# A 16-batch attention and expert kernel: three small products laid out anew on TensorE, with new orders

### What does this kernel compute?

```python
def _moore_penrose_pinv(x, num_iters):            # on attn2, 64x64 per head, 6 iterations
    V = x
    for _ in range(num_iters):
        KV = x @ V
        V = 0.25 * V @ (13.0*I - KV @ (15.0*I - KV @ (7.0*I - KV)))
    return V
# first attention: 16 heads of 16, q_l and k_l are means over 8 rows (64 landmarks)
attn1 = softmax(q @ k_l.T); attn2 = softmax(q_l @ k_l.T); attn3 = softmax(q_l @ k.T)
out = attn1 @ (pinv(attn2) @ (attn3 @ v))
...
x = x + attn(layernorm(x))                        # x is (16, 512, 256) f32
x = x + cross_attention(layernorm(x), ctx, mask)  # 64 keys, 16 heads
x = x + expert_ffn(layernorm(x))                  # adds hidden + 0.3 * out of one expert per batch
```

### What does the change do?

The steps of `a` become one step on two banks and four tiles; `y` takes two banks and four tiles; `x2T` becomes four transposes of 128x128, each of two neighbouring pairs, and `attn2T` changes its layout: its halves of the partitions now hold neighbouring pairs. ScalarE empties `x2T` in four activations in place of one and `a` in two pairs of activations, each over 64 partitions; VectorE empties `y` in four operations in place of two. The order tables are drawn up anew: the lags now run from 0 to 3, a list of its own is added for the beginning, and the list for the end is new.

```diff
-    return 2 if step[0] in ("f", "kx", "iT", "iZ", "jT", "jZ") else 1
+    return 2 if step[0] in ("f", "kx", "a", "y", "iT", "iZ", "jT", "jZ") else 1
...
-    return steps + LAST_STEPS
+    return FIRST_STEPS + steps + LAST_STEPS
...
# ScalarE, x2T
-                    return s.activation(attn2T[:], per_pair(tile(i, step)[:]), ACT.Copy).then_inc(act_done, 1)
+                    src = tile(i, step)[:].rearrange("p (j h c) -> p j h c", h=2, c=LM)
+                    for r in range(2):
+                        for h in range(2):
+                            last = s.activation(by_pairs(attn2T)[lanes(h), :, r], src[lanes(r), :, h], ACT.Copy)
+                    return last.then_inc(act_done, 1)
# ScalarE, a
-                    s.activation(uz[:, q, 0:LM], o[:, 0:256].rearrange("p (a b) -> p a b", a=4), ACT.Copy)
-                    return s.activation(ut[:, q, :], o[:, 256:512].rearrange("p (a b) -> p a b", a=4), ACT.Copy).then_inc(act_done, 1)
+                    o = per_pair(tile(i, ("a",), n)[:])
+                    s.activation(uz[lanes(n), :, 0:LM], o[lanes(n)], ACT.Copy)
+                    return s.activation(ut[lanes(n), :, :], o[lanes(1 - n)], ACT.Copy).then_inc(act_done, 1)
# VectorE, y
-                        last = v.tensor_scalar(y_bd[q, :, DH * h:DH * h + DH], src[q], 0.25, None, ALU.mult)
+                        src = tile(i, step, h)[:, 0:LM].rearrange("p (j d) -> p j d", d=DH)
+                        for r in range(2):
+                            last = v.tensor_scalar(by_pairs(y_bd)[lanes(h), :, r, DH * h:DH * h + DH], src[lanes(r)],
+                                                   0.25, None, ALU.mult)
# TensorE, x2T
-                    for j in range(PAIRS):
-                        for r in range(2):
-                            q = slice(64 * r, 64 * r + 64)
-                            last = mm(o[q, j * LM:(j + 1) * LM], attn2[q, j, :], ident[q, q],
-                                      start=True, stop=True)
+                    for j in range(4):
+                        last = nc.tensor.transpose(o[:, j * P:(j + 1) * P], flat(attn2[:, 2 * j:2 * j + 2, :]), ident[:])
# TensorE, a (per_head ran 8 products on the tiles (q, q))
-                    per_head(o, attn2T, attn2, LM, n)
-                    last = per_head(o[:, 256:512], attn2, attn2T, LM, n)
+                    for j in range(PAIRS):
+                        q = slice(j * LM, j * LM + LM)
+                        for r in range(2):
+                            mm(tile(i, step, r)[lanes(r), q], attn2T[lanes(r), j, :], attn2[lanes(r), j, :],
+                               start=True, stop=True)
+                            last = mm(tile(i, step, r)[lanes(1 - r), q], attn2[lanes(r), j, :], attn2T[lanes(r), j, :],
+                                      start=True, stop=True)
# TensorE, y
-                    for j in range(PAIRS):
-                        for r in range(2):
-                            q = slice(64 * r, 64 * r + 64)
-                            last = mm(o[q, j * DH:(j + 1) * DH], attn2T[q, j, :], uz[q, j, LM:LM + DH],
-                                      start=True, stop=True)
+                    for j in range(4):
+                        for h in range(2):
+                            for r in range(2):
+                                last = mm(tile(i, step, h)[lanes(r), j * DH:(j + 1) * DH], attn2T[lanes(h), 2 * j + r, :],
+                                          uz[lanes(h), 2 * j + r, LM:LM + DH], start=True, stop=True)
```

More of the change, by code:

```diff
@@ L51 @@
[L51 to L55, removed]
@@ new lines @@
+    D.logit-3 S.ew1-3 P.o1.1-2 P.o1.0-2 D.mx3.0.3-1 D.o1.1-2 P.xnTc.0-3 P.s2-1 A.xnTc.0-3 G.base-3 D.o1.0-2
+    P.w1.0-2 D.s2-1 A.e2-1 D.mx3.0.1-1 P.w1.1-2 D.w1.0-2 D.soft2-1 D.w1.1-2 D.mx3.0.2-1 D.lnB.0-2 P.h.0-3
+    P.x2T-1 D.lnB.1-2 P.h.1-3 A.h.1-3 P.h.3-3 P.h.2-3 A.h.3-3 G.xr-1 G.rsB-2 P.s3.1-1 D.v.1-1 S.ew2-3
+    A.x2T-1 A.h.2-3 S.x A.nmB-2 D.mx3.1.0-1 D.mx3.1.3-1 P.a-1 P.xnTb.1-2 D.mx3.1.2-1 G.lnB.0-2 A.h.0-3
+    P.xnTb.0-2 D.mx3.1.1-1 D.lnA D.mp3-1 A.a.0-1 A.xnTb.0-2 A.xnTb.1-2 P.y3.1-3 A.a.1-1 G.row-3 P.qx.1-2
@@ new lines @@
+    G.lnA A.qx.1-2 P.qx.0-2 D.y3.1-3 P.mT3-1 D.mT3-1 A.qx.0-2 P.sx.1-2 P.sx.0-2 D.mxx.1.2-2 D.mxx.1.3-2
+    D.mxx.0.3-2 D.mxx.1.0-2 D.mxx.0.1-2 D.mxx.0.2-2 D.mxx.1.1-2 P.y3.0-3 D.mxx.0.0-2 P.s1.0-1 D.y3.0-3
+    P.t3.0-1 D.mx1.0.0-1 D.mx1.0.1-1 A.out.1-3 A.e3.0.0-1 A.out.0-3
+"""
+FIRST = """
+    S.x@0 S.w2.2@0 D.lnA@0 S.fc@0 P.f.2@0 S.w2.3@0 S.w2.1@0 P.f.1@0 P.f.3@0 G.lnA@0 D.nmA@0 A.f.2@0
+    P.xnTa.1@0 P.xnTa.0@0 S.w2.7@0 A.f.3@0 G.xr@0 S.w2.5@0 P.fb@0 A.xnTa.1@0 A.xnTa.0@0 P.k.0@0 P.q.1@0
+    A.k.0@0 A.f.1@0 S.w2.6@0 P.k.1@0 D.lmk.0@0 P.q.0@0 P.f.7@0 A.k.1@0 S.x@1 G.cst@0 D.lmk.1@0 A.q.0@0
+    A.q.1@0 D.fb@0 P.f.6@0 A.f.7@0 A.f.6@0 G.kbd@0 D.lnA@1 D.lmq.0@0 P.s1.1@0 P.s1.0@0 D.mx1.1.0@0
+    D.mx1.1.2@0 D.mx1.0.2@0 S.w2.0@0 D.mx1.1.3@0 P.v.1@0 P.f.0@0 D.lmq.1@0 G.qbd@0 G.ksq@0 D.mx1.0.1@0
+    G.lnA@1 P.s2@0 D.mx1.1.1@0 P.f.5@0 D.s2@0 D.v.1@0 D.mx1.0.0@0 A.f.0@0 P.s3.0@0 A.e2@0 A.f.5@0 P.xnTa.0@1
+    S.w2.4@0 D.soft2@0 D.mx1.0.3@0 D.mx3.0.1@0 P.v.0@0 D.mx3.0.3@0 D.mx3.0.0@0 A.xnTa.0@1 P.s3.1@0 D.v.0@0
+    P.x2T@0 D.mx3.1.0@0 P.f.4@0 A.x2T@0 D.mx3.1.2@0 D.mx3.1.3@0 D.mp1@0 A.f.4@0 D.mx3.1.1@0 P.xnTa.1@1
+    D.mx3.0.2@0 S.cn@0 P.mT1@0 P.a@0 A.mT1@0 D.mp3@0 P.t1.0@0 P.mT3@0 A.xnTa.1@1 D.mT3@0 A.a.0@0 A.e1.0.3@0
+    S.ctx@0 A.e1.0.0@0 P.t3.0@0 P.q.0@1 A.e1.0.2@0 A.a.1@0 A.e1.0.1@0 A.e3.0.1@0 A.e3.0.3@0 P.t1.1@0
+    A.e3.0.0@0 A.e3.0.2@0 P.zT.0@0 A.q.0@1 A.e1.1.0@0 P.t3.1@0 A.e1.1.1@0 A.e1.1.2@0 P.q.1@1 A.e3.1.1@0
+    A.e3.1.0@0 A.e3.1.2@0 A.e3.1.3@0 P.zT.1@0 P.den1.0@0 A.zT.1@0 G.b7.0.0@0 G.b7.0.1@0 A.zT.0@0 P.z@0
+    P.iT.0@0 D.z@0 P.iZ.0@0 D.wb.0.0@0 P.kx.0@0 A.q.1@1 D.lmq.0@1 D.rec1.0.0@0 A.az.0.0@0 A.az.0.1@0
+    A.e1.1.3@0 D.wb.0.1@0 D.rec1.0.1@0 P.jZ.0@0 P.jT.0@0 P.k.1@1 D.lmq.1@1 D.uz.0.1@0 D.ut.0.1@0 G.b7.1.1@0
+    D.uz.0.0@0 D.ut.0.0@0 D.kx.0@0 P.iZ.1@0 G.b7.1.0@0 P.iT.1@0 A.az.1.0@0 G.qbd@1 D.wb.1.0@0 D.wb.1.1@0
+    A.k.1@1 P.k.0@1 A.az.1.1@0 P.jT.1@0 P.jZ.1@0 D.lmk.1@1 D.ut.1.0@0 A.k.0@1 D.ut.1.1@0 D.lmk.0@1
+    D.uz.1.0@0 G.b7.2.0@0 G.b7.2.1@0 P.vx@0 D.uz.1.1@0 P.s3.0@1 D.vx@0 P.iT.2@0 D.mx3.0.3@1 P.iZ.2@0
+    D.wb.2.0@0 D.wb.2.1@0 A.az.2.1@0 D.mx3.0.1@1 A.az.2.0@0 D.mx3.0.2@1 P.jT.2@0 D.ut.2.1@0 P.jZ.2@0
+    D.ut.2.0@0 G.kbd@1 P.s3.1@1 D.uz.2.0@0 G.ksq@1 D.uz.2.1@0 D.mx3.0.0@1 P.iZ.3@0 A.az.3.0@0 G.b7.3.0@0
+    D.mx3.1.0@1 G.b7.3.1@0 A.az.3.1@0 D.mx3.1.2@1 P.iT.3@0 P.den1.1@0 D.wb.3.0@0 D.wb.3.1@0 P.jT.3@0
+    D.mx3.1.1@1 P.s1.0@1 D.mx3.1.3@1 D.ut.3.0@0 D.ut.3.1@0 P.jZ.3@0 G.b7.4.0@0 D.mx1.0.0@1 P.v.1@1
+    D.mx1.0.3@1 D.uz.3.1@0 D.uz.3.0@0 G.b7.4.1@0 P.iZ.4@0 P.iT.4@0 D.mx1.0.1@1 D.rec1.1.0@0 D.wb.4.1@0
+    P.s2@1 D.wb.4.0@0 A.az.4.1@0 A.az.4.0@0 P.jT.4@0 D.mp3@1 D.mx1.0.2@1 P.jZ.4@0 P.mT3@1 D.ut.4.0@0
+    D.ut.4.1@0 D.uz.4.1@0 D.v.1@1 P.v.0@1 D.mT3@1 D.uz.4.0@0 D.v.0@1 P.t3.0@1 D.s2@1 A.e3.0.1@1 G.b7.5.1@0
+    G.b7.5.0@0 G.kxbd@0 P.iT.5@0 P.iZ.5@0 A.e3.0.0@1 A.e3.0.3@1 D.wb.5.1@0 D.wb.5.0@0 A.az.5.0@0 P.s1.1@1
+    A.az.5.1@0 D.rec1.1.1@0 D.mx1.1.0@1 P.jZ.5@0 D.uz.5.1@0 D.uz.5.0@0 A.e3.0.2@1 A.e2@1 D.mx1.1.1@1
+    P.zT.0@1 A.zT.0@1 P.y@0 D.y@0 P.t3.1@1 D.soft2@1 P.o1.0@0 P.o1.1@0 A.e3.1.3@1 A.e3.1.2@1 A.e3.1.1@1
+    A.e3.1.0@1 P.x2T@1 P.zT.1@1 A.x2T@1 A.zT.1@1 P.a@1 P.z@1 D.o1.0@0 D.o1.1@0 P.w1.1@0 D.z@1 D.mx1.1.2@1
+    A.a.1@1 D.w1.1@0 D.mx1.1.3@1 P.w1.0@0 A.a.0@1 G.b7.0.1@1 G.b7.0.0@1 P.iZ.0@1 A.az.0.0@1 P.iT.0@1
+    P.kx.1@0 A.az.0.1@1 D.w1.0@0 D.mp1@1 P.mT1@1 A.mT1@1 D.wb.0.0@1 G.xr@1 D.wb.0.1@1 D.lnB.0@0 D.kx.1@0
+    P.jZ.0@1 P.jT.0@1 D.ut.0.0@1 D.uz.0.0@1 D.uz.0.1@1 G.lnB.0@0 D.ut.0.1@1 P.t1.0@1 A.e1.0.2@1 A.e1.0.1@1
+    P.iZ.1@1 D.lnB.1@0 G.b7.1.0@1 G.b7.1.1@1 G.rsB@0 S.x@2 P.iT.1@1 A.az.1.1@1 A.az.1.0@1 D.wb.1.1@1
+    D.wb.1.0@1 P.t1.1@1 A.e1.0.0@1 A.e1.0.3@1 P.jT.1@1 A.e1.1.3@1 D.lnA@2 P.jZ.1@1 D.uz.1.0@1 P.den1.0@1
+    D.ut.1.1@1 D.uz.1.1@1 A.nmB@0 A.e1.1.2@1 A.e1.1.1@1 D.ut.1.0@1 P.xnTb.0@0 P.xnTb.1@0 P.iZ.2@1 G.b7.2.1@1
+    G.b7.2.0@1 P.iT.2@1 A.xnTb.0@0 A.xnTb.1@0 D.wb.2.1@1 A.az.2.1@1 P.qx.1@0 A.e1.1.0@1 P.qx.0@0 A.az.2.0@1
+    A.qx.1@0 A.qx.0@0 G.lnA@2 D.wb.2.0@1 D.rec1.0.0@1 D.rec1.0.1@1 P.jT.2@1 P.jZ.2@1 D.ut.2.0@1 D.uz.2.1@1
+    D.uz.2.0@1 D.ut.2.1@1 S.f.3@0 P.sx.1@0 D.mxx.1.0@0 D.mxx.1.1@0 D.mxx.1.3@0 G.b7.3.0@1 P.xnTa.1@2
+    G.b7.3.1@1 P.xnTa.0@2 P.iZ.3@1 P.iT.3@1 D.wb.3.1@1 P.den1.1@1 A.az.3.1@1 A.xnTa.0@2 D.wb.3.0@1
+    A.az.3.0@1 P.jT.3@1 P.jZ.3@1 A.xnTa.1@2 D.uz.3.0@1 D.mxx.1.2@0 D.ut.3.0@1 P.k.0@2 P.sx.0@0 A.k.0@2
+    D.rec1.1.0@1 P.q.1@2 D.uz.3.1@1 P.q.0@2 D.mxx.0.2@0 D.ut.3.1@1 D.mxx.0.0@0 D.mxx.0.3@0 G.b7.4.1@1
+    G.b7.4.0@1 A.q.1@2 A.q.0@2 D.lmk.0@2 P.iT.4@1 D.lmq.1@2 P.iZ.4@1 A.az.4.1@1 S.f.0@0 P.k.1@2 A.az.4.0@1
+    D.mxx.0.1@0 D.wb.4.0@1 D.wb.4.1@1 P.jT.4@1 D.lmq.0@2 D.rec1.1.1@1 A.k.1@2 G.qbd@2 P.s3.0@2 D.lmk.1@2
+    G.ksq@2 D.ut.4.1@1 D.ut.4.0@1 P.jZ.4@1 D.mx3.0.2@2 D.uz.4.1@1 D.uz.4.0@1 P.s2@2 D.mx3.0.3@2 P.iZ.5@1
```

(66 more changed lines are left out.)

274 lines of the change are left out of this document (119 added, 155 removed).

### What did one profiled run look like?

The page is one execution under the profiler, slowest core; times in us unless marked ns, Lnnn a source line. Parts: engine busy times, 40 slices in busy tenths (PEclk is TensorE's granted clock), DMA queues, the critical chain, the costliest instruction groups (busy, mean ns, idle before and its releaser), DMA issues.

```text
span 1444.1 us, 54637 instructions
## 1 busy us (share of the span) xinstructions
PE 1406.6 (97%) x24180; PEld 927.0 (64%) x24180; DVE 1028.2 (71%) x2162; ACT 666.8 (46%) x1202; POOL 569.6 (39%) x799
## 2 busy tenths in 40 slices
...
GB/s 274 62 5 75 2 52 17 37 32 37 24 10 51 18 37 31 37 25 9 51 17 38 25 26 35 16 38 31 37 24 12 49 17 37 24 11 5 35 29 81
DMA packets 40540, 53.25 MB, mean 37 GB/s; under 512 B 9698, under 2 KB 30450, under 8 KB 40306
## 3 DMA queue, kind: packets, MB, share of 16 engines
...
## 4 chain that ended last, share of the span: by engine, by line
PE 92%; DVE 5%; issue 2%; POOL 1%; ACT 0%; DVEq 0%; POOLq 0%; ACTq 0%
PE bank L1226 44%; PE bank L1244 8%; PE bank L1476 7%; PE bank L1254 6%; PE bank L1463 5%; PE bank L1431 2%; PE bank L1372 2%; PE bank L1325 2%; PE bank L1304 2%; PE bank L1234 2%; PE bank L1444 2%; PE bank L1361 2%; PE bank L1339 1%; PE bank L1465 1%; PE bank L1422 1%
## 5 line engine op out<-in xcount | busy, mean ns | idle before, releaser
L686 POOL TENSOR_TENSOR b<-ut,eye 128x256 f32<-128x256 f32 x192 | 136.4, 730 | 349.7 <-DVE ut L1066 320.2
L1096 DVE TENSOR_REDUCE m<-bank 128x8 f32<-128x512 f32 x128 | 82.3, 682 | 69.3 <-PE bank L1431 69.3
L1226 PE MATMUL bank<-xnT_a,wqkv 128*128 128x512 f32 x256 | 123.9, 607 | 0.0
L1226 PE MATMUL bank<-xnT_c,w1e 128*128 128x512 f32 x256 | 119.8, 604 | 0.0
L1226 PE MATMUL bank<-w2e,hT 128*128 128x256 f32 x512 | 117.9, 384 | 0.9 <-ACT hT L911 0.9
L1122 DVE RECIPROCAL oT_x<-bank 128x256 f32<-128x256 f32 x64 | 107.5, 1723 | 15.1 <-PE bank L1476 15.0
L1122 DVE RECIPROCAL oT<-bank 128x256 f32<-128x256 f32 x64 | 111.9, 1750 | 3.3 <-PE bank L1476 3.3
L1226 PEld LDWEIGHTS bank<-w2e,hT 128*128 128x128 f32 x512 | 94.9, 190 | 16.1 <-issue 1.7
L845 ACT ACTIVATE az<-bank 128x320 f32<-128x320 f32 x192 | 69.3, 401 | 76.2 <-PE bank L1244 73.6
L864 ACT ACTIVATE pT_x<-bank,neg_bias 128x512 f32<-128x512 f32 x128 | 78.0, 689 | 51.2 <-PE bank L1465 51.2
L1057 DVE SCALAR_TENSOR_TENSOR wb<-bank,eye 128x256 f32<-128x256 f32 x192 | 72.9, 413 | 34.7 <-PE bank L1244 34.6
...
## 6 DMA issues: line engine op xcount, KB each, us to landing
...
```

Source lines behind the costliest of these rows:

```text
L686: return g.tensor_tensor(b7[:, q, :], ut[:, q, :], eye[28 if it else 7][:].unsqueeze(1) .broadcast_to([P, 4, LM]), ALU.subtract).then_inc( ...
L1096: return v.tensor_reduce(m[x][:, :, j, 2 * k:2 * k + 2], tile(i, ("s" + x, k), j)[:].rearrange("p (t h c) -> p t h c", t=T, h=2), AX.X, AL ...
L1226: last = mm(dst, lhsT, rhs, start=(k == 0), stop=(k == len(pairs) - 1))
```

### How long did it take before?

| what | value |
|---|---|
| time, median of 3 | 1443.07 us (1442.46 to 1445.51) |
| span of the profiled execution | 1444.1 us |
| TensorE matmuls (PE) busy | 1406.6 us (97%) |
| VectorE (DVE) busy | 1028.2 us (71%) |
| ScalarE (ACT) busy | 666.8 us (46%) |
| GpSimd (POOL) busy | 569.6 us (39%) |
| chain that ended last | PE 92%, DVE 5%, issue 2% |
| granted TensorE clock, whole span | 0.992 |
| 0 to 20 us: PE busy | 14.31 us |
| 100 to 150 us: PE busy, granted clock | 41.99 us, 0.86 |
| 1250 to 1444 us: PE busy | 175.14 us of 194 (92.77 + 46.16 + 36.21) |

### What was expected?

The prediction took TensorE to bound the kernel: 37.4 us spared on `a`, `y` and `x2T` took 1443.1 to 1405.7 us, and 3 us for the new orders led to 1403 us, with a range of 1392 to 1416.

### Faster or slower?

Change in run time: -1.6%.

The changed kernel takes 1421.04 us (median of 4 runs, 1419.18 to 1421.89) against 1442.84 us for the kernel before. The ratio is 0.9841, with a 95% interval of 0.9828 to 0.9855: 1.6% faster, 18 us above the 1403 forecast and outside its range of 1392 to 1416. The profiled executions, from which all traces here come, differ by more than the medians (1445.5 and 1421.5 us), as the one of the kernel before lies 2.7 us above its median.

A forecast was written before the change was run, and what follows sets the result against it.

The forecast's parts named there:

- TensorE bounds the kernel: Whole kernel: TensorE's matmuls busy 1406.6 of 1444.1 us, and 497.8 of 500 us in the steady middle.
- the transposes: `x2T` on TensorE: 512 small transposes at 18.4 us become 64 of 128x128 at 8.6, sparing 9.8 us.
- the first squares: `a` on TensorE: four tiles in turn instead of two diagonal ones, from 41.3 to about 21.7 us, sparing 19.6.
- the last product: `y` on TensorE: 512 products at 18.5 us would cost 10.5 on four tiles, sparing 8.0 us.
- nearly one to one: End of the kernel: whatever TensorE is spared, 37.4 us in all, should shorten the total time almost equally.
- The new orders count for little either way: Order tables: small effect, since TensorE's 37 us of idling lie mostly in the first 150 and last 190 us.
- The sum of 37.4 us: TensorE's savings on `a` (19.6), `y` (8.0) and `x2T` (9.8) together, or 2.3 us per batch.
- The 3 us for the list for the beginning: Opening of the kernel: an order list made for it may win back some TensorE idling, put at 3 us.
- The added work: Per batch: about 2 us more on ScalarE and two small VectorE operations; the longer path can hide behind other batches.
- the sign of being slower: New orders with three-turn lags: waits of some 2.5 us in each of 16 batches, giving about 1447 us; slower had chance 0.03.

### Why was the prediction right in direction and missed the size?

The forecast was 1403 us: TensorE bounds the kernel, the three products on the array (`x2T`, the transposes; `a`, the first squares; `y`, the last product) spare it 37.4 us, that comes off the end nearly one to one, and the new orders add 3. Of these 40 us 22 came. Three terms failed: TensorE was spared 32.2 us, 5 less than forecast; some 9 of the 32.2 didn't come off the end, most of them in the opening; and the orders by themselves gave nothing. The direction was in part luck, for it hung on the orders, which the forecast held to count for little: the same layout in the old orders is slower than the kernel before.

**TensorE bounds the kernel: right for the kernel before, but with next to no room in one stretch of each turn.** In the eight steady turns, from `a` of batch 4 to `a` of batch 12, TensorE was busy 677.3 of 679.5 us before. But the old orders set the three products into a stretch of each turn where VectorE, busy 71% on average, runs for 13 us without a gap from the last product's eviction to the one that the long softmax waits for. TensorE's own steps just filled that stretch; it waited for nothing there. With the new layout put into the old orders the stretch took 14.29 us in place of 14.45, the spared time became waits of TensorE for VectorE, and the kernel took 1449.2 us against 1444.3. With VectorE's maxima inside the run cut from 0.68 to 0.28 us that same kernel took 1432.2, while the kernel before with the same cut took 1441.7 (0.9992 of its time, 0.9980 to 1.0005). Shortening VectorE's reciprocals, which lie ahead of the run, didn't separate the two (1443.1 and 1443.5).

**The new orders count for little either way: this step failed.** Alone, on the old layout, they do count for nothing (1443.9 us, ratio 1.0001). But they are what lets the layout gain at all: together the two give 1421.0, with the layout alone there is a loss of 0.3%. The forecast treated layout and orders as two terms of a sum; they are one change. The new orders move the first squares from 12.5 to 17 us behind the last product, out of the full VectorE run, and a steady turn then falls by 2.1 us, about all that TensorE was spared. That this one move of the many in the new orders does it is read from the timelines; no run made it alone.

**The sum of 37.4 us: one term was mis-sized.** The first squares were costed at 41.3 us before and 21.7 after, 19.6 spared. The 41.3 added two rows whose products alternate in blocks of 16 and overlap at every change. From start to next start the step took 2.01 us per batch before, 32.2 in all, and 1.09 after, 17.5 in all: 14.7 spared. The transposes gave 10.3 (forecast 9.8) and the last product 7.2 (forecast 8.0). The sum is 32.2.

The mechanism of that term was right: the 64 product instructions of one batch last 1.16 us on four tiles where they lasted 2.08 on the diagonal two. The Trainium skill, "TensorEngine Tiling (Array Packing)", section "Key Properties", says that different tiles can load weights and multiply in parallel; the trace agrees.

**Nearly one to one at the end: it held in the steady turns and in the end, and failed in the opening.** Against the kernel with the new orders alone, the profiled span fell by 25.1 us: 16.7 in the eight steady turns, 8.3 in the end, none in the opening, up to the first squares of batch 4. By the count of products, 16.1, 7.4 and 8.7 us of the 32.2 lie in these three. In the opening TensorE was busy for 7.0 us less and reached batch 4 at the same time (374.15 against 374.17 us). Of its added idle time there, 3.0 us are time in which the profile shows nothing that it waited for, 1.4 a longer wait for a load, 1.4 lie just ahead of or in `a`, and 0.9 before the first product. By the medians (1443.9 and 1421.0 us) 22.9 of the 32.2 us were won. The granted clock doesn't make this difference: its median over the runs is 0.996 with the new orders alone and the same to 0.001 in the changed kernel.

**The 3 us for the list for the beginning: failed.** The new orders alone won nothing (ratio 1.0001). In single executions the opening is 2.2 us shorter with them (376.41 to 374.17), at a granted clock of 1.00 in place of 0.98, although the first product starts at 9.67 us in place of 5.69; the steady turns are 2.9 longer (679.48 to 682.35). Differences of this size are within what executions of one kernel differ by. With the loads for the expert fusion put first again, as in the kernel before, the changed kernel took 1418.7 us, too close to 1421.0 to be told apart by the times.

**The added work and the sign of being slower.** The estimate of 2 us per batch more on ScalarE was right: with the layout alone it was busy for 698.5 us in place of 666.8. In the changed kernel it is back at 666.6, mostly because the new orders make 20 fewer loads of its function tables (62 in place of 82, 1.28 us each). The forecast named one way to a slower kernel, waits of 2.5 us per batch from the new orders. They didn't come: TensorE idles 5.8 us in the eight steady turns, 0.7 per batch, where it idled 2.2.

So the main cause of the 1.6% is the layout, which spares TensorE 2.0 us per batch, and that it shows at all is due to the new orders, by the timelines because they take the spared products out of a run of VectorE work. The Trainium skill, "TensorEngine Tiling (Array Packing)", section "PSUM Bottleneck", says that tiling speeds up TensorE but not the emptying of PSUM, and that after a fourfold speedup this may become the bottleneck. The trace of the layout alone agrees in part, and at a speedup of less than two (2.01 to 1.09 us for `a`): of the 13.15 us of VectorE's run about 9 are operations that read a bank, the rest sums and norms. Left open is why the waits in the opening arose, and whether the new orders' steady turn is really 0.36 us longer on the old layout.
